# Region masks carried by the maxima products, a bias table from shifted identities, and a new order of work

## The diff under test

- The region products are gone. Row maxima (16 rows per tile) are transposed with four more rows that hold 32768 or 0 by region, and the product that subtracts the maxima contracts over 20 rows in place of 16, with the regions in its stationary side.
- The table: 64 small transposes, eight DVE copies ahead of them and a DMA that doubled the table become one ACT pass with a shifted address pattern, eight transposes, a DVE copy and 16 products with slices of the identity, which write both halves.
- The experts' bias: products of fp32 gates and biases become products of high and low parts on rows 0, 32 and 64 on, in the one-pass type, and the transposes (E2t) are a phase apart from the products (E2s).
- All orders are new (P3, the last split of weights, moves behind S23.0; the first experts of pair 1 come before E2t.1), and FILL grows from 32 to 38 products.

```diff
@@ -83,35 +83,35 @@
 
 ORDER = {engine: [(name, int(pair)) for name, pair in (item.split(".") for item in order.split())] for engine, order in {
 "tensor": """
-        G1.0 G2a.0 G2b.0 G1.1 G3a.0 G2a.1 G2b.1 G3b.0 G3c.0 T1.0 T4.0 T2.0 G3d.0 G3a.1 G3b.1 G4q.0 G3c.1 G4k.0 G3d.1
-        M0.0 M1.0 M2.0 M3.0 T3.0 Mr.0 Ws0.0 G4q.1 G4k.1 Ws1.0 Wv0.0 M0.1 M1.1 M2.1 M3.1 Ws2.0 Wt0.0 Wv1.0 Ws3.0 Mr.1
-        Wv2.0 Wv3.0 Wt1.0 Wt2.0 Wt3.0 WOt.0 Ws0.1 WOp.0 Ws1.1 Wv0.1 Ws2.1 L1t.0 Wv1.1 Ws3.1 Wt0.1 L2.0 Wt1.1 LM1a.0
-        LM1b.0 Wv2.1 LM1c.0 Wv3.1 Wt2.1 Wt3.1 LM2a.0 WOt.1 LM2b.0 LM1r.0 LM2c.0 WOp.1 S10.0 S11.0 V10.0 S12.0 V11.0
-        S13.0 L1t.1 LM2r.0 V12.0 V13.0 S20.0 LT1.0 S21.0 V20.0 S22.0 V21.0 L2.1 S23.0 LM1a.1 V22.0 LM1b.1 LM1c.1 LM2a.1
-        LM2b.1 V23.0 LM1r.1 LT2.0 LM2c.1 LOt.0 S10.1 LOp.0 LM2r.1 S11.1 V10.1 S12.1 V11.1 S13.1 E1a.0 V12.1 V13.1 S20.1
-        LT1.1 S21.1 E1b.0 S22.1 V20.1 V21.1 E1c.0 S23.1 V22.1 X0.0 V23.1 E2s.0 LT2.1 X1.0 LOt.1 X2.0 LOp.1 X3.0 X4.0
-        E1a.1 X5.0 E1b.1 X6.0 E1c.1 X7.0 E2s.1 X0.1 X1.1 X2.1 X3.1 X4.1 X5.1 X6.1 X7.1
+        G1.0 G2a.0 G2b.0 G1.1 T1.0 G3a.0 G2a.1 T2.0 G2b.1 G3b.0 G3c.0 G3d.0 G3a.1 G3b.1 T3.0 T4.0 T6.0 G4q.0 G4k.0 G3c.1
+        G3d.1 M0.0 M1.0 M2.0 M3.0 Mr.0 Ws0.0 G4q.1 G4k.1 Ws1.0 M0.1 Wv0.0 M1.1 M2.1 Ws2.0 Wv1.0 Ws3.0 M3.1 Wt0.0 Mr.1
+        Wt1.0 Wv2.0 Wv3.0 Wt2.0 Wt3.0 WOt.0 Ws0.1 WOp.0 Ws1.1 Wv0.1 Ws2.1 L1t.0 Wt0.1 Wv1.1 Ws3.1 L2.0 Wt1.1 Wv2.1
+        LM1a.0 LM1b.0 Wv3.1 Wt2.1 Wt3.1 LM1c.0 WOt.1 LM2a.0 LM1r.0 S10.0 LM2b.0 V10.0 S11.0 LM2c.0 WOp.1 S12.0 V11.0
+        S13.0 V12.0 LM2r.0 V13.0 S20.0 LT1.0 S21.0 V20.0 S22.0 V21.0 L1t.1 S23.0 V22.0 V23.0 L2.1 LT2.0 LM1a.1 LM1b.1
+        LM1c.1 LM2a.1 LM2b.1 LM1r.1 LM2c.1 LOt.0 S10.1 LM2r.1 S11.1 LOp.0 V10.1 S12.1 V11.1 S13.1 V12.1 E1a.0 V13.1
+        S20.1 LT1.1 S21.1 E1b.0 S22.1 V20.1 V21.1 E1c.0 S23.1 X0.0 E2t.0 V22.1 V23.1 E2s.0 LT2.1 X1.0 LOt.1 X2.0 LOp.1
+        X3.0 X4.0 E1a.1 X5.0 E1b.1 X6.0 E1c.1 X0.1 X7.0 E2t.1 X1.1 E2s.1 X2.1 X3.1 X4.1 X5.1 X6.1 X7.1
     """,
     "scalar": """
-        G1.0 P1.0 G2b.0 G1.1 G3a.0 G2b.1 G3b.0 G3c.0 T2.0 G3d.0 G3a.1 G3n.0 T2x.0 G3b.1 G4q.0 G4k.0 G3c.1 G3d.1 G4o.0
-        Mr.0 G3n.1 Ws0.0 G4q.1 G4k.1 Ws1.0 Wv0.0 Ws2.0 Wv1.0 P2.0 P3.0 Ws3.0 Mr.1 Wv2.0 G4o.1 Wv3.0 WOt.0 Ws0.1 Ws1.1
-        L1n.0 Wv0.1 Ws2.1 L1t.0 Ws3.1 Wv1.1 L2.0 Wv2.1 Wv3.1 WOt.1 LM1r.0 S10.0 S11.0 L1n.1 S12.0 Q1a.0 S13.0 L1t.1
-        LM2r.0 Q1b.0 S20.0 S21.0 S22.0 Q2a.0 L2.1 S23.0 Q2b.0 LM1r.1 LOt.0 S10.1 LM2r.1 S11.1 E1n.0 S12.1 S13.1 Q1a.1
-        E1a.0 Q1b.1 S20.1 S21.1 E1b.0 S22.1 E1c.0 S23.1 Q2a.1 E2s.0 Q2b.1 LOt.1 E1n.1 E1a.1 E1b.1 E1c.1 E2s.1
+        G1.0 P1.0 G2b.0 G1.1 G3a.0 G2b.1 T2.0 G3b.0 G3c.0 G3d.0 T2x.0 G3n.0 G3a.1 G3b.1 G4q.0 G4k.0 G3c.1 G3d.1 G4o.0
+        Mr.0 G3n.1 Ws0.0 G4q.1 G4k.1 Ws1.0 G4o.1 Wv0.0 Ws2.0 Ws3.0 Wv1.0 Mr.1 Wv2.0 Wv3.0 P2.0 WOt.0 Ws0.1 Ws1.1 L1n.0
+        Wv0.1 Ws2.1 L1t.0 Wv1.1 Ws3.1 L2.0 Wv2.1 Wv3.1 WOt.1 LM1r.0 S10.0 S11.0 S12.0 Q1a.0 S13.0 L1n.1 LM2r.0 Q1b.0
+        S20.0 S21.0 S22.0 L1t.1 S23.0 Q2a.0 P3.0 Q2b.0 L2.1 LM1r.1 LOt.0 S10.1 S11.1 LM2r.1 S12.1 E1n.0 S13.1 Q1a.1
+        E1a.0 Q1b.1 S20.1 S21.1 E1b.0 S22.1 E1c.0 Q2a.1 S23.1 E2t.0 Q2b.1 LOt.1 E1n.1 E1a.1 E1b.1 E1c.1 E2t.1
     """,
...
@@ -123,8 +123,8 @@
-FILL = {("LM1b", 1): 4, ("LM2b", 0): 16, ("S23", 0): 4, ("Ws0", 1): 6, ("Ws1", 0): 2}
+FILL = {("LM1b", 1): 8, ("LM1c", 1): 4, ("LM2a", 0): 12, ("M0", 1): 4, ("M1", 0): 2, ("S10", 0): 2, ("Ws0", 1): 6}
...
@@ -296,13 +297,15 @@
...
-        gT = [b[:, NT * D:NT * D + TOK] for b in (qkf0, qkf1)]
+        gT = [nc.alloc_sbuf_tensor_at(f"gT{p}", [P, TOK], F32R, offset=base + 4 * NT * D) for p, base in enumerate(qkf_base)]
+        g_wide = ring[:, 0, 0:NT * P].rearrange("p (t n) -> p t n", t=NT)
...
@@ -364,25 +367,20 @@
...
-                if phase == "T5":
-
-                    b, c = BUF["T3", 0, 0]
-                    wait(sp, free[b], c + 1)
-                    sp.dma_start(ebias[NW:P], ebias[0:NW]).then_inc(table_doubled, 16)
...
@@ -416,11 +414,15 @@
                     pool.wait_ge(w_high, len(W_CHUNKS) + 1)
                     pool.tensor_tensor(g_l[:], graw[:], g_h[:].bitcast(F32), ALU.subtract).then_inc(g_low, 1)
 
+                    pool.wait_ge(g_low, 1)
+                    pool.wait_ge(eb_high, 1)
+                    pool.tensor_tensor(eb_rows[32:64], eb[32:64], eb_rows[32:64].bitcast(F32), ALU.subtract).then_inc(eb_ready, 1)
+
                 if phase == "E0":
 
-                    b, c = BUF["E1a", i, 0]
-                    wait(pool, full[b], c + 1)
-                    pool.memset(gT[i], 0.0).then_inc(S["gt_zero"], 1)
+                    pool.wait_ge(eb_ready, 1)
+                    wait(pool, ofull[1], at(OFULL[1], "Wv3", 1, 1))
+                    pool.memset(ring[:, 0, 0:NT * P], 0.0).then_inc(wide_zero, 1)
...
@@ -465,7 +468,9 @@
                 if phase == "T2x":
 
                     act.wait_ge(prep_v, 3)
-                    act.activation(tab[:, 3, :], tab[:, 2, :], ACT.Exp, scale=16.0).then_inc(prep_a, 1)
+                    flat = tab[:, 2, :]
+                    shifted = bass.AP(flat.tensor, flat.offset, [list(flat.ap[0]), [1, WIN], [REL, REL], [1, WIN]])
+                    act.activation(by_column.rearrange("h c (a b) -> h c a b", b=WIN), shifted, ACT.Exp, scale=16.0).then_inc(prep_a, 1)
...
@@ -553,11 +558,10 @@
                     b, c = BUF["L2", i, 0]
                     wait(act, free[b], c + 1)
                     act.activation(ao[i][1][:], aq[i][1][:].bitcast(F32), ACT.Identity, scale=odd_rows[:]).then_inc(S["l_odd"], 1)
-                if phase == "E2s":
-
-                    wait(act, S["p6_full"], at("p6_full", "E2s", i, 1))
-                    wait(act, S["gt_zero"], at("gt_zero", "E0", i, 1))
-                    act.activation(gT[i][0:EXPERTS, :], p6[0:EXPERTS, :], ACT.Copy).then_inc(S["p6_free"], 1)
+                if phase == "E2t":
+
+                    wait(act, S["p6_full"], at("p6_full", "E2t", i, 1))
+                    act.activation(gT[i][:], p6[:], ACT.Copy).then_inc(S["gt_high"], 1)
...
@@ -743,16 +747,14 @@
...
                 if phase == "T3":
 
-                    v.wait_ge(prep_a, 2)
-                    for c in range(WIN):
-                        o = v.tensor_copy(by_column[:, c, :].rearrange("h (a b) -> h a b", b=WIN),
-                                          tab[:, 3, :].rearrange("h (a b) -> h a b", b=REL)[:, :, c:c + WIN])
-                    o.then_inc(prep_v, 1)
-                if phase == "T5":
-
                     b, c = BUF["T3", 0, 0]
                     wait(v, full[b], c + 1)
-                    v.tensor_copy(ebias[0:NW], pb[b][0:NW, :].rearrange("p (q h) -> p h q", h=HEADS)).then_inc(free[b], 1)
+                    v.tensor_copy(by_row, pb[b][0:REL * WIN, 0:WIN * HEADS]).then_inc(free[b], 1)
+                if phase == "T5":
+
+                    b, c = BUF["T6", 0, 0]
+                    wait(v, full[b], c + 1)
+                    v.tensor_copy(ebias[:], pb[b][:].rearrange("p (q h) -> p h q", h=HEADS)).then_inc(free[b], 1)
...
@@ -881,6 +883,18 @@
...
+                    v.wait_ge(wide_zero, 1)
+                    wait(v, S["g_ready"], at("g_ready", "E1c", i, 1))
+                    if i == 1:
+                        wait(v, S["p6_full"], at("p6_full", "E2t", 0, 1))
+                    v.tensor_copy(g_wide[:, :, 0:96].rearrange("p t (c n) -> p t c n", c=3)[:, :, :, 0:EXPERTS],
+                                  gates[i][:, 4].unsqueeze(2).to_broadcast([P, NT, 3, EXPERTS])).then_inc(S["g_wide"], 1)
+                if phase == "E2l":
+
+                    wait(v, S["gt_high"], at("gt_high", "E2t", i, 1))
+                    v.tensor_tensor(gT[i][64:64 + EXPERTS], p6[64:64 + EXPERTS, :], gT[i][64:64 + EXPERTS].bitcast(F32),
+                                    ALU.subtract).then_inc(S["p6_free"], 1)
...
@@ -957,7 +971,8 @@
                 if phase[:2] == "Ws":
 
                     t = int(phase[2])
-                    v.wait_ge(table_doubled, 16)
+                    b, c = BUF["T6", 0, 0]
...
@@ -1078,12 +1093,23 @@
                 if phase == "T3":
 
                     b, c = BUF["T3", 0, 0]
-                    pe.wait_ge(prep_v, 4)
+                    pe.wait_ge(prep_a, 2)
                     wait(pe, free[b], c)
-                    for q in range(NW):
-                        a = WIN * (WIN - 1 - q // WIN)
-                        o = pe.transpose(pb[b][0:NW, HEADS * q:HEADS * q + HEADS], by_column[:, WIN - 1 - q % WIN, a:a + NW],
+                    for q in range(WIN):
+                        o = pe.transpose(pb[b][0:REL * WIN, HEADS * q:HEADS * q + HEADS], by_column[:, WIN - 1 - q, :],
                                          ident[0:HEADS, 0:HEADS])
+                    o.then_inc(full[b], 1)
+                if phase == "T6":
+
+                    b0, c0 = BUF["T3", 0, 0]
+                    b, c = BUF["T6", 0, 0]
+                    wait(pe, free[b], c)
```

(105 more changed lines are left out.)

4 lines of the change are left out of this document (1 added, 3 removed).

## What the kernel has to compute

```python
x = x + window_attention(group_norm(x))   # 8x8 windows, shifted by 4, 16 heads of 16
t = t + causal_attention(layer_norm(t))   # 256 tokens of an image, 16 heads of 16
t = t + experts(layer_norm(t))            # top 2 of 8 experts
# window attention
logits = (qn @ kn.T) * scale + 16 * sigmoid(bias)   # bias: MLP of 225 relative places, by head
logits = where(region of the key != region of the query, -inf, logits)
o = softmax(logits) @ v
# experts
gates = softmax(x @ gate_w.T + gate_b)              # the two largest are kept
out = sum over the kept e of gates[e] * (x @ expert_w[e].T + expert_b[e])
```

## Where the time went without the edit

| | before |
|---|---|
| median time, us (3 runs, 309.5 to 312.93) | 309.73 |
| profiled execution, us | 311.24 |
| its span on the slowest core, us (cores 303.6 to 309.4) | 309.4 |
| PE busy, us | 263.4 (85%) |
| DVE busy, us | 183.2 (59%) |
| ACT busy, us | 119.4 (39%) |
| chain that ended last, by engine | PE 65%, DVE 20%, ACT 7%, DMA 4%, issue 3% |
| line 1281 (region products) in that chain | 2% |

### Profiler output for the unedited kernel

One profiled execution on the slowest core, in us unless ns is written; L12 is line 12 of the kernel. 1 busy time (PEld: TensorE's weight loads), 2 busy tenths in 40 slices (PEclk: granted clock), 3 DMA queues, 4 the chain that ended last, 5 costly groups with the idle time before them and its releaser, 6 DMA issues.

```text
span 309.4 us, 7482 instructions; the slowest of 8 cores (303.6 to 309.4 us)
## 1 busy us (share of the span) xinstructions
PE 263.4 (85%) x3276; PEld 193.7 (63%) x3276; DVE 183.2 (59%) x411; ACT 119.4 (39%) x231; POOL 4.8 (2%) x14
## 2 busy tenths in 40 slices
PE   0468968998996798796998999968999989897995
PEld 0357755775464666584656778535767678666884
DVE  2485778657727537606878431387542467849775
ACT  1446467048077454634121865601386401110000
POOL 4000000000000000000000000000000000000000
PEclk9999998559555589988599999987999999999999
DMA  6991000050000000000000000000000000000100
GB/s 127 283 314 48 2 0 3 2 172 2 2 2 2 2 2 3 2 2 0 2 3 0 4 2 0 2 0 2 3 2 2 2 0 19 17 17 1 35 18 34
DMA packets 5888, 8.81 MB, mean 28 GB/s; under 512 B 1844, under 2 KB 4768, under 8 KB 5600
## 3 DMA queue, kind: packets, MB, share of 16 engines
q1 hardware_dynamic: 5408, 8.18, 9.0%
q10 hardware_dynamic: 288, 0.13, 0.3%
q0 software_dynamic: 160, 0.02, 0.0%
HBM read 7.02 MB, written 1.05 MB: 26 GB/s over the span
## 4 chain that ended last, share of the span: by engine, by line
PE 65%; DVE 20%; ACT 7%; DMA 4%; issue 3%; SPq 0%; DVEq 0%; ACTq 0%
PE p L995 25%; PE p L1375 4%; DVE lm L925 4%; DMA w_raw<-in_w_all 4%; PE p L1357 3%; PE p L1297 3%; ACT ring L606 3%; PE p L1346 2%; PE p L1013 2%; DVE res L716 2%; PE p L1216 2%; PE p L1281 2%; PE p L1034 2%; PE p L1206 2%; PE p L1313 2%
## 5 line engine op out<-in xcount | busy, mean ns | idle before, releaser
L716 DVE SCALAR_TENSOR_TENSOR res<-p,gates,res 128x256 f32<-128x256 f32 x64 | 30.8, 483 | 6.9 <-PE p L995 4.5
L925 DVE TENSOR_REDUCE lm<-p 128x4 f32<-128x1024 f32 (+1 forms) x24 | 28.1, 1219 | 9.1 <-PE p L1216 9.1
L588 ACT ACTIVATE split_buf<-p 128x768 f32<-128x768 f32 x32 | 24.2, 808 | 17.6 <-PE p L1357 16.1
L995 PE MATMUL p<-w_h,s_h 128*128 128x256 f32 (+1 forms) x80 | 26.2, 328 | 2.7 <-DVE s_l L798 2.7
L606 ACT ACTIVATE ring<-p 64x512 f32<-64x512 f32 x32 | 18.9, 591 | 24.9 <-PE p L1297 24.6
L995 PE MATMUL p<-w_h 128*128 128x512 f32 x64 | 25.7, 402 | 0.9 <-DVE res L716 0.9
L995 PE MATMUL p<-w_l,s_h 128*128 128x256 f32 (+1 forms) x80 | 25.5, 319 | 0.0
L995 PE MATMUL p<-w_h,s_l 128*128 128x256 f32 (+1 forms) x80 | 25.5, 319 | 0.0
L995 PE MATMUL p<-w_h,w_l 128*128 128x512 f32 x64 | 25.0, 390 | 0.0
L995 PE MATMUL p<-w_l,w_h 128*128 128x512 f32 x64 | 24.9, 389 | 0.0
L995 PEld LDWEIGHTS p<-w_h,s_h 128*128 128x128 f32 x80 | 16.1, 202 | 4.7 <-issue 3.5
(11 more groups left out here) (235 smaller groups left out, 541.2 us busy)
## 6 DMA issues: line engine op xcount, KB each, us to landing
w_raw<-in_w_all SPq DMA_DIRECT2D x4, 512.0 KB, 10.0
w_raw<-in_w_all SPq DMA_DIRECT2D x2, 1024.0 KB, 12.9
res<-in_x_nat SPq DMA_DIRECT2D x2, 512.0 KB, 4.6
out<-res SPq DMA_DIRECT2D x8, 128.0 KB, 1.7
oT<-in_x_win SPq DMA_DIRECT2D x1, 512.0 KB, 6.5
ring<-in_x_win SPq DMA_DIRECT2D x1, 512.0 KB, 12.5
ebias<-ebias SPq DMA_DIRECT2D x1, 256.0 KB, 3.1
pick<-in_c_pick SPq DMA_DIRECT2D x1, 128.0 KB, 6.2
```

What stands on the lines that cost most here:

```text
L588: act.activation(ring_l[:, 2 * (m % 2) + s], pb[b][:].rearrange("p (h c) -> p h c", h=2)[:, :, 0:384], ACT.Exp).then_inc(free[b], 1)
L716: v.scalar_tensor_tensor(res[i][:, t, :], pb[b][:, D * k:D * k + D], gates[i][:, 4, t, e:e + 1], res[i][:, t, :], ALU.mult, ALU.add).then_ ...
L925: v.tensor_reduce(dst, src, AX.X, ALU.max).then_inc(free[b], 1)
L995: o = pe.matmul(dst, lhs[a](k), rhs[b](k), start=first and n == 0, stop=n == len(terms) - 1, skip_group_check=not first)
```

## Expected

PE was taken to bound the kernel where the change acts; 6 (region products) + 1.5 (table) + 2.5 (weight splits) + 3.5 (end) - 2 (fills, DVE steps) - 3 (new waits) is 8.5 us saved, so 301 us, range 294 to 309.

## Measured

New time over old: 0.933, so faster.

The changed kernel takes 289.86 us (median of 4 runs, 288.48 to 292.18) beside 310.63 us for the kernel before on the same chip: a ratio of 0.933, 95% interval 0.924 to 0.942. Its profiled execution has a span of 286.7 us on the slowest core (282.3 to 286.7 us).

The account below looks back on a forecast made before the run.

Parts of the forecast that it names:

- The sum began with the region products: Window score tiles: eight tiles give back about 11 us of PE time, counted as 6 us of chain.
- 20 rows last as long as 16: Product that subtracts the maxima: with 20 rows it should last as long as with 16.
- The weight splits' place: 2.5 us: Between 92 and 108 us, where ACT splits weights: the last split moves far back, worth an estimated 2.5 us.
- The table: 1.5 us: Table's 64 transposes, 3.5 us on the chain: eight transposes and 16 products remain, earlier; 1.5 us counted.
- The end: 3.5 us: End: cheaper expert bias products 1.5 us, pair 1's covered transposes 1.5, half that for pair 0; together 3 to 4.
- a quarter of the old ones: End, second product with the experts' biases, 1.99 us on the chain: a quarter in the one-pass type, 1.5 us less.
- More fill products cost time: Six more fill products and two more DVE steps cost about 2 us.
- the largest term of the sum: Window score tiles: the 6 us of chain counted for removing the region products.

## Afterwards

### Why the prediction was wrong

The main cause of the 6.7% is the new order of the phases with its new fill places, not the region masks. With the old orders under all of the new operations the kernel took 314.25 us, 8.3 points of the old time more than the changed kernel and 1.6% more than the kernel before; with the region products alone put back it took 289.94 us, where the changed kernel takes 289.86. What the orders do is seen in the window attention: with every old operation under the new orders it took 81.6 us in place of 101.5, at a granted clock of 0.95 in place of 0.72 (medians of the cores). The orders alone are not the whole: that kernel took 300.24 us (2.8% gained), and the rest needs the new table and bias operations, which fit into the places that the orders give them. With the old ones the maxima started 7.6 us later than in the changed kernel and the end took 4.4 us longer.

- **The sum began with the region products: 6 us of chain would be saved.** This step failed. Moving the masks alone in the kernel before gained 0.4%: on the slowest core, of 8.2 us of PE time 5 became waits, the longest of them 4.5 us for ACT's weight splits. In the changed kernel the products could come back nearly free, 9 us of products for 1.5 us of busy time: the window attention was then granted a clock of 0.90 in place of 0.80. A time share on the chain was taken for a saving, without asking what stood behind it and what the work did to the clock.
- **The clock was not in the sum.** That hid most of what the window attention gains: the sum put at nothing what the new orders would do to the clock. The page showed seven slices of 40 at half clock, PE was 96% busy in one such stretch, and the sum left it as it was. With the old operations under the new orders PE was busy 20.3 us less in the window attention, some 15 us of it (an estimate, less what moved out of the stretch) by the clock. In one place the clock fell: the scores of pair 1 ran at 0.72 and took 22.9 us, where they had run at 1.00 and taken 18.7; with the region products back they ran at 0.97 and took 21.2. Over the whole window attention the clock still rose, from 0.72 to 0.80. Under the old orders the new operations ran at 0.74 there and PE waited 22.7 us; under the new ones at 0.80 and 14.3 us. The largest single part put back is the four short maxima phases of pair 1, which stand spread among score tiles: in one block again, with the phases around them back too, they cost 2.7 points, and on the slowest core the same products took 77.45 us at 0.68 in place of 69.64 us at 0.80, with the waits unchanged (in the medians the loss is half clock, half waits). Under the new orders the region products put back raised the clock from 0.80 to 0.90; but under the old orders taking them out did not lower it (0.72 to 0.74), and the stretch of the kernel before that was busy for 14.46 of 15 us at 0.50 shows that a PE which reads as busy can still be held at half clock.
- **20 rows last as long as 16.** Right: the median record is 224 ns in both kernels, on their slowest cores.
- **The weight splits' place: 2.5 us.** Right in kind, too small: putting them back cost 1.9 points, and PE waited 5 us longer in the window attention. With the old orders ACT held PE for 4.8 us there.
- **The table: 1.5 us.** Open in size: its old place costs 1.1 points, within the intervals of the two ratios; but the old operations at the new place make the maxima start 7.6 us late. The price lay in DVE's copies and 64 small transposes, 4.2 us of waiting and 3.2 us of products.
- **The end: 3.5 us.** Near, and a little small: this stage is 5.1 us shorter in the median (4.4 us on the slowest cores). The new products with the biases were estimated at a quarter of the old ones. The kernel before shows such a ratio where products follow one another: at the end its 128x512 products with `w_h` and `w_l`, of the type of the new ones, start 0.23 us apart, 0.11 us for 256 columns, and the old products of 256 columns, two records each, 0.46 us apart. The four new ones start 0.15 us apart and took over a third, 0.73 us in place of 2.01. Putting the order of the end back cost 2.3 points and took the stage to 63.9 us, as long as before the change; with all the old orders under the new bias operations it was longer than it had been (68.0 us), with 5.9 us of waits for DVE's low parts.
- **More fill products cost time.** The sign is doubtful: without all twelve in the window attention the kernel lost 1.3 points. The six that the change adds were not taken out by themselves.

That the direction came out right is in part luck: the largest term of the sum was worth almost nothing, and a gain that was not in the sum stood in its place.

### What to carry to other kernels

Read the granted clock of a PE-bound stretch before pricing what is taken out of it: at half clock the same products took about twice as long here (1.82 us against 0.88 us for four region products). Taking large products out can go with a lower clock that eats most of their time, as it did here under the new orders (0.90 to 0.80, 1.5 us less PE time for 9 us of products) and not under the old ones (0.72 to 0.74). Try short phases spread among the score tiles (in one block again, with the phases around them, they cost 2.7 points), and keep long preparatory work of other engines out of the stretch (the weight splits put back into it cost 1.9 points). Test an order and an operation both separately and together, since here the operations alone lost 1.6%, the orders alone gained 2.8% and both gained 6.7%. And read a stage on all cores: behind the loss under the old orders the slowest core shows more busy time than waiting, the medians more waiting.

### What was not expected of the hardware

Putting 32 products of 128 x 512, busy for 9 us, into the window attention raised PE's busy time by 1.5 us (69.9 to 71.4 us, medians of the cores), with the granted clock going from 0.80 to 0.90. Under the old orders the same products left without a fall of the clock (0.72 to 0.74). Of eleven kernels here the two that spent the least time at half clock (21.1 and 22.7 us) are the two that combine the region products with the new orders; one of them is as fast as the changed kernel and the other 3.9 points slower, so a high clock alone does not make the time. What decides the clock was not tried and stays open.
